# First two softmax attentions: V projection placed ahead of PE's waits for the mask and for the subtracted scores

**Profile.** The page is one execution under the profiler, slowest core; times in us unless marked ns, Lnnn a source line. Parts: engine busy times, 40 slices in busy tenths (PEclk is TensorE's granted clock), DMA queues, the critical chain, the costliest instruction groups (busy, mean ns, idle before and its releaser), DMA issues. The chain is left out here.

```text
span 2107.0 us, 79157 instructions
## 1 busy us (share of the span) xinstructions
PE 1857.7 (88%) x31023; PEld 1452.0 (69%) x31023; DVE 1629.4 (77%) x3786; ACT 1329.5 (63%) x3796; POOL 1132.4 (54%) x1424
## 2 busy tenths in 40 slices
PE   5999987979999979999989995899886663799998
PEld 4777754757777758888867763778675442677776
DVE  6888877867777768888856667677555998699998
ACT  4777775656666656666545545556544674699997
POOL 6777744875555525555568873644554243233332
PEclk9999997999999989999999997999998785799999
DMA  5222212001212138000001110135652530000000
GB/s 125 53 53 52 52 39 60 1 18 52 85 52 86 40 58 57 1 1 1 1 25 40 42 29 24 43 132 161 201 199 70 148 96 19 2 19 19 19 19 23
DMA packets 185351, 116.68 MB, mean 55 GB/s; under 512 B 82556, under 2 KB 177432, under 8 KB 181272
## 3 DMA queue, kind: packets, MB, share of 16 engines
q1 hardware_dynamic: 173656, 74.27, 14.7%
q0 software_dynamic: 8064, 35.97, 4.9%
q10 hardware_dynamic: 3264, 1.38, 0.3%
HBM read 83.28 MB, written 28.27 MB: 53 GB/s over the span
## 5 line engine op out<-in xcount | busy, mean ns | idle before, releaser
L1557 POOL TENSOR_TENSOR L1f_hl<-L1f_h,L1f_hh 128x512 fp32r<-128x512 f32 x128 | 167.3, 1308 | 125.6 <-DVE L1f_hh L1569 125.6
L1516 ACT ACTIVATE L1f_h<-L1f_H,L1f_w_b 128x512 f32<-128x512 f32 x192 | 132.4, 690 | 100.8 <-PE L1f_H L969 96.1
L409 POOL TENSOR_TENSOR L3f_wide<-L3f_flat,head_of_row 128x512 f32<-128x512 f32 x64 | 67.2, 1050 | 185.9 <-PE L3f_S L500 167.3
L1569 DVE CAST L1f_hh<-L1f_h 128x512 fp32r<-128x512 f32 x192 | 126.2, 664 | 33.2 <-ACT L1f_h L1516 31.2
L1942 DVE TENSOR_TENSOR L2f_both_h<-L2f_both_G,L2f_both_act 128x512 f32<-128x512 f32 x114 | 78.6, 690 | 94.3 <-ACT L2f_both_act L1917 60.2
L1917 ACT ACTIVATE L2f_both_act<-L2f_both_A 128x512 f32<-128x512 f32 x114 | 68.2, 598 | 122.5 <-PE L2f_both_G L969 88.4
L659 DVE TENSOR_REDUCE L1a_mx<-L1a_S 128x16 f32<-128x1024 f32 x64 | 78.4, 1225 | 75.4 <-PE L1a_S L500 75.4
L409 POOL TENSOR_TENSOR L1a_wide<-L1a_flat,head_of_row 128x512 f32<-128x512 f32 x64 | 66.7, 1042 | 125.1 <-ACT L1a_flat L635 125.1
L1834 POOL DMA_INDIRECT token_y<-L1f_w_w,L2f_both_token x88 | 89.2, 1014 | 76.9 <-DVE L1f_w_w L1961 53.1
L659 DVE TENSOR_REDUCE L0a_mx<-L0a_S 128x16 f32<-128x1024 f32 x64 | 78.3, 1224 | 35.6 <-PE L0a_S L500 35.5
L907 DVE COPY_PREDICATED L2a_weights<-L2a_mask_raw,L2a_S 128x1024 f32<-128x1024 int32 x64 | 86.5, 1352 | 19.8 <-PE L2a_S L824 19.8
(11 more groups left out here) (560 smaller groups left out, 6850.3 us busy)
## 6 DMA issues: line engine op xcount, KB each, us to landing
L0a_mask_raw<-mask SPq DMA_DIRECT2D x256, 32.0 KB, 1.9
expert_split<-L1a_split_halves SPq DMA_DIRECT2D x7, 1152.0 KB, 5.1
L2f_both_xhat<-sorted_x SPq DMA_DIRECT2D x22, 258.0 KB
sorted_x<-L1f_zero SPq DMA_DIRECT2D x4, 1408.0 KB, 21.4
L0a_ctxT<-ctx_T SPq DMA_DIRECT2D x64, 64.0 KB, 1.9
L1a_ctxT<-ctx_T SPq DMA_DIRECT2D x64, 64.0 KB, 1.9
L1a_mask_raw<-mask SPq DMA_DIRECT2D x256, 0.1 KB
L2a_ctxT<-ctx_T SPq DMA_DIRECT2D x64, 64.0 KB, 2.4
```

The lines of the kernel that those rows point to most:

```text
L409: pool.tensor_tensor(wide[:, s], flat[:, s, :].rearrange("p (b n) -> p b n", b=B2).unsqueeze(2).broadcast_to([P, B2, 4, S]), c.head_of_row ...
L1516: act.activation(h[:, q % 3, :], psH[:, q % 2, :], ACT.Relu, bias=b1[:, q:q + 1]).then_inc(h_kept, 1)
L1557: pool.tensor_tensor(hl[:, q % 3, :], h[:, q % 3, :], hh[:, q % 3, :], ALU.subtract).then_inc(hl_pool, 1)
L1569: dve.tensor_copy(hh[:, q % 3, :], h[:, q % 3, :]).then_inc(hh_made, 1)
```

**Old kernel.**

| | us |
|---|---|
| median of three runs | 2117.54 (2111.51 to 2121.74) |
| profiled execution, first to last instruction | 2107.0 |
| PE matmuls busy | 1857.7 (88%) |
| DVE busy | 1629.4 (77%) |
| PE weight loads busy | 1452.0 (69%) |
| ACT busy | 1329.5 (63%) |
| POOL busy | 1132.4 (54%) |
| first to last V projection load of L0a | 26.0 to 285.0 |
| first to last V projection load of L1a | 468.6 to 754.2 |

**Reference program.**

```python
# L0a: mask is [128, 1, 64, 64]
query = (q @ W_q + b_q); key_ = (k @ W_k + b_k); value = (v @ W_v + b_v)   # then split in 16 heads
scores = jnp.einsum('bhqd,bhkd->bhqk', query, key_) / np.sqrt(D_K)
scores = jnp.where(mask == 0, jnp.float32(NEG), scores)
attn = jax.nn.softmax(scores, axis=-1)
x = jnp.einsum('bhqk,bhkd->bhqd', attn, value)
return x.transpose(0, 2, 1, 3).reshape(B, S, HEADS * D_K) @ W_o + b_o
# L1a: no scale and no biases; scores = scores + rel_bias[:, bucket(k - q)]; mask is per key, [128, 1, 1, 64]
```

**Change tried.** Where `masked`, the waits for `mask_made` and `less_made` move from ahead of the V projection to behind it, ahead of the first matmul that writes the scores. The wait for `less_made` then stands at the same place in all three attentions. L3f's order is as it was.

```diff
                 for u, s in at(i, r, 4):
                     wait(pe, qk_kept, u + 2, NT)
                     wait(pe, v_kept, u)
-                    if masked:
-                        wait(pe, mask_made, u + 1)
-                        wait(pe, less_made, u)
                     if not moe:
                         mm = pe.matmul(psQKV[:, 256:384], ctx_sb[:, s, :], w["v"][:, 0, :], start=True, stop=True,
                                        skip_group_check=True)
...
                     mm.then_inc(v_done, 1)
                 for u, s in at(i, r, 4):
 
-                    if not masked:
-                        wait(pe, less_made, u)
+                    if masked:
+                        wait(pe, mask_made, u + 1)
+                    wait(pe, less_made, u)
                     if rel is not None:
                         for g in range(4):
                             pe.matmul(psS[:, g, 0:256], rel["flip"][:, :],
```

**Predicted.** PE was taken as the bound, nearly full but standing 0.20 us per steady step before V for DVE's subtraction. 113 x 0.20 + 1.1, say 24 us, off the 2117.5 median gave 2093.5, range 2084 to 2108.

**Effect.** The edit saved 0.73% of the run time.

The changed kernel takes 2101.66 us, median of five runs (2097.84 to 2105.74), against 2117.54 (2109.02 to 2121.74) of five runs of the kernel before on the same chip: ratio 0.9927, 95% interval 0.9906 to 0.9949. The medians lie 15.9 us apart; by the ratio the kernel is 0.73% faster. Forecast were 24 us. The time lies inside the range, 8 us above the predicted 2093.5.

What follows compares the result with a forecast made beforehand.

Steps and rivals of the forecast that it cites:

- V without the two waits: In L0a and L1a, V's first load moves 0.20 us earlier per steady step, to 0.11 behind the last transpose load.
- The gap is PE's own: Rival, chance 0.07: the idle before V in L0a and L1a stays; only longer stalls go, 2 to 3 us; 2115.
- The matmul rows: In L0a matmuls fill 49.83 of 50 us; taken at their word they leave about 1 us in 264.
- second rival: Chance 0.10: next wait takes half; L1a's bias load exposes 0.11, L0a's V copies take 0.06 to 0.1; 2105 us.
- The slower rival: Chance 0.03: a wait, met or not, holds the next load 0.20; L0a unchanged, L1a's bias load adds 12.8 us; 2130.
- The release before Q: In L0a, Q waits for ACT's V copies; with Q earlier, 0.18 us is left, 0.06 after a 0.12 release.
- The wait is met 0.22 early and costs nothing; the cover is V's own 0.42: In L0a, the moved waits ahead of the mask's load are released 0.22 us before PE gets there, V's load taking 0.42.
- The sum: 113 steps x 0.20 us over both attentions plus 1.1 for longer stalls: 23.7, say 24 us; floor 0, ceiling 27.
- longer stalls: At L0a's start and end, steps where the subtraction is later save 0.42 in place of 0.20, about 1.1 us extra.
- The forecast's own band: Whole kernel, 2087 to 2102 us, chance 0.80: gains of 27 to 18 us, and three us either way for the runs.
- start and end lie outside: Reason given for the runs' median, 2117.5, standing 10.5 us above the profiled span, 2107.0.

Runs made afterwards that it cites:

- The square of experiments: Changed kernel with subtraction's wait in its own instruction or on the matmul, Q's V-copies wait unmoved or moved: L0a 255.5, 253.6 and 248.2, 244.7 us.

**Why the prediction was nearly right, and where it was short.**

**V without the two waits: right.** The 0.31 became 0.11 in both attentions, the idle before V went from 22.9 + 4.2 us to 0.4, and the kernels with one wait moved show that the subtraction was the one that held it. "The gap is PE's own" is refuted by the same rows. The matmul rows, which taken at their word left about 1 us in L0a, set no limit: L0a is 3.3 us shorter, and 258.8 - 244.7 = 14.1 with both late waits on their matmuls.

**L1a: right to 0.01.** 4.31 for 4.30, and 11.6 us for 63 steps. The second rival's exposed bias load did not come: it stands 0.22 behind V, 0.21 before, and its first matmul starts 0.03 after it in both kernels (601.70 and 601.73; 600.89 and 600.92 before), where that rival had put 0.11.

**The slower rival** asked whether a wait, met or not, keeps the load behind it from moving up. V passed met waits at 0.11 again, Q too in the two kernels with its late wait moved, and its 2130 is refuted. But it was the one rival that looked at the wait itself, and there is something to it: 0.076 us for each met wait instruction in a row of twenty, and some 7 us through the long steps.

**The release before Q: mis-sized.** "0.18 is left; with the 0.12 that a release took above, 0.06" took V's release as Q's. Q's takes 0.22 from the end of the V copies, so it starts late by 0.03 or 0.04 in each step, and the plain step is 3.91. That is 63 x 0.035 = 2.2 us, the second rival's "0.06 to 0.1 in L0a" in a smaller size. The square of experiments gives 2.0 and 3.5.

**"The wait is met 0.22 early and costs nothing; the cover is V's own 0.42": the step that failed.** It looked at when the wait is met and not at what follows it. In steady steps it is met early. But by the order of two lines it had become an instruction of its own, in front of a dense stretch of PE's program, and there L0a has 8.4 us of long steps where the kernel before has 1.6, so that 6.8 of the gain went. Exchanging the two lines gives 255.5 - 248.2 = 7.3 us back. That form of the wait is shown as the cause, by edits both ways. That the long steps are waits for PE's program itself is read from the traces: the stops stand where a block of 256 begins, and end 1.20 to 1.56 us after that block's packet. Why the form of the wait brings the blocks so close to their packets is argued, from how far ahead the wait instructions run. Where V's wait had the same form, before the change, V's load of 0.42 lay between it and the dense loads; that this was the cover is an inference. In the changed kernel's trace PE stands 0.7 to 1.3 us at such a place in a long step.

**The sum.** 24 forecast; by halves of 113 x 0.20 that is 11.3 in L1a, where 11.6 came, and 12.4 in L0a (with 1.1 for longer stalls), where 3.3 came. The forecast's own band, 2087 to 2102, holds the measured 2101.66 at its edge: its lower gain, 18 us, allowed for "some steps giving less", not for steps that turn longer. That the time still lies in the band is partly luck: three us of it were left for the runs. 15 us together is what the profile shows at the end of L1a (14.9) and what the medians show (15.9). The profiled span shows 10.9, because what follows L1a, code that the change doesn't touch, took 2107.0 - 754.2 = 1352.8 us in the one profile and 2096.1 - 739.3 = 1356.8 in the other. In the profiles of the experiments it took between 1349.8 and 1365.8 with no tie to the edit, so these 4 us are the spread of runs. Nor does "start and end lie outside" explain the 10.5 us that I saw between span and median: after the change the profiled execution took 2097.84 with a span of 2096.1, 1.7 outside, and in all runs on record that have a span it is 1.7 to 3.0. The rest was the choice of run.

**What would have shown it.** The list had the steps (L1a right, L0a 3.91 for 3.87), "issue" under 3 (it is 0), and "0.05 or more of idle before the mask, bias or Q loads" as the sign of the second rival. That sign came, in L0a alone, not in every step but as 0.7 to 1.3 us in one of 13.

**What to carry to other kernels.**

When a wait is moved, look up what it becomes in the built program: whether the matmul carries it or an instruction of its own, and what is queued behind that instruction; in L0a the wait that comes last was better on the matmul itself (248.2 us) than in a separate instruction ahead of a row of short loads (255.5). How much that is worth depends on what follows: in L1a, where the wait has the same two forms and the loads behind it are longer, the stage took 273.8 us with the one and 272.9 with the other. A gain worked out from a steady step needs the steps that are not steady as well: take the list of all steps, and set the sum of what lies above the plain step beside the gain. Judge a stage by the times at which it begins and ends, since code that isn't touched differed by some microseconds from one profile to the next (1349.8 to 1365.8 here).

**What the runs showed of the hardware.**

- A met wait in an instruction of its own cost PE 0.076 us in a row of twenty (1.52 us of a step); in the trace they start 0.11 apart.
- The same late wait let Q start 0.22 us after its releaser from the first of two wait instructions. From the second of the two, or on the matmul, the plain step went from 3.91 to 3.88, with Q 0.11 behind the last of the transposes ahead of it.
- The traces hold one 16.4 KB packet of q8 for every 256 instructions of PE's program (252 for 64,528), and none of the 3522 blocks of 256 counted beside them began sooner than 1.18 us after its packet's end. In the changed kernel PE stood for 0.7 to 1.3 us in or just ahead of a row of equal weight loads where a block began, once in 12 or 13 steps of 236 instructions, where the wait that it had stood at was in a separate instruction just ahead of that row; with that wait on the matmul no gap at these lines was put down to "issue". The kernel before, with V between wait and row, has one of 0.6 in the score loads.
